# A three-phase decoder layer: order of weight splits and small loads at each phase start, and positions of two loop steps

**Trace summary.** One profiled execution on the slowest core, in us unless ns is written; L12 is line 12 of the kernel. 1 busy time (PEld: TensorE's weight loads), 2 busy tenths in 40 slices (PEclk: granted clock), 3 DMA queues, 4 the chain that ended last, 5 costly groups with the idle time before them and its releaser, 6 DMA issues. The chain is left out here.

```text
span 4566.9 us, 71571 instructions
## 1 busy us (share of the span) xinstructions
PE 4093.4 (90%) x24960; PEld 2777.1 (61%) x24960; DVE 3916.6 (86%) x5620; ACT 2375.8 (52%) x4702; POOL 3249.5 (71%) x1560
## 2 busy tenths in 40 slices
PE   4898889999889888859999995999999999999998
PEld 3666667666666666636666663555555555555554
DVE  4999999999999999947777776889898989898996
ACT  4666666666666666626555553334343434343443
POOL 2999999999999999933334343666666666666665
PEclk8999999999999999979999997999999999999999
DMA  3111111111111111122222224223222322232222
GB/s 109 47 49 41 50 44 49 43 47 50 52 43 51 52 52 47 47 79 84 75 103 83 106 77 155 93 88 102 89 97 89 98 91 97 89 100 93 97 90 73
DMA packets 96642, 344.46 MB, mean 75 GB/s; under 512 B 10051, under 2 KB 10819, under 8 KB 95045
## 3 DMA queue, kind: packets, MB, share of 16 engines
q1 hardware_dynamic: 96324, 340.16, 21.7%
HBM read 297.66 MB, written 42.47 MB: 74 GB/s over the span
## 5 line engine op out<-in xcount | busy, mean ns | idle before, releaser
L621 POOL TENSOR_TENSOR h<-u,b_all 128x1024 f32<-128x1024 f32 x512 | 1195.7, 2359 | 12.5 <-PE y_acc L328 12.5
L437 ACT ACTIVATE decay<-delta,a_neg 128x256 f32<-128x256 f32 x2048 | 853.2, 463 | 651.1 <-DVE h L552 522.2
L328 PE MATMUL y_acc<-h,ident 128*128 128x256 f32 x4096 | 989.3, 393 | 127.1 <-POOL h L630 86.5
L328 PEld LDWEIGHTS y_acc<-h,ident 128*128 128x128 f32 x4096 | 786.4, 196 | 291.6 <-POOL h L630 100.6
L545 DVE TENSOR_TENSOR_SCAN decay<-decay,h 128x1024 f32<-128x1024 f32 x320 | 730.9, 2284 | 26.1 <-ACT decay L437 26.1
L1952 POOL TENSOR_TENSOR act_w<-act_w 128x1024 f32<-128x1024 f32 x128 | 315.6, 2466 | 500.4 <-ACT act_w L1625 500.4
L1189 POOL TENSOR_TENSOR e<-e,inv 128x1024 f32<-128x1024 f32 x128 | 242.3, 1893 | 488.2 <-DVE inv L1069 488.2
L630 POOL TENSOR_TENSOR h<-h,c_all 128x1024 f32<-128x1024 f32 x192 | 464.9, 2421 | 80.6 <-DVE h L545 80.6
L40 PE MATMUL front<-x_t,w_in 128*128 128x256 f16 x3072 | 382.3, 285 | 108.6 <-DVE conv L497 63.2
L1942 POOL TENSOR_TENSOR ex<-exp_xy 128x2048 f32<-128x2048 f32 x128 | 466.5, 3644 | 1.2 <-issue 1.2
L545 DVE TENSOR_TENSOR_SCAN h<-decay,h 128x1024 f32<-128x1024 f32 x192 | 438.2, 2282 | 31.7 <-ACT decay L437 30.8
(11 more groups left out here) (190 smaller groups left out, 6904.5 us busy)
## 6 DMA issues: line engine op xcount, KB each, us to landing
w_ffn<-w_late_parts SPq DMA_DIRECT2D x128, 1024.0 KB, 5.0
b_all<-bc SPq DMA_DIRECT2D x64, 512.0 KB, 3.8
c_all<-bc SPq DMA_DIRECT2D x64, 512.0 KB, 4.6
piece<-in_w_late SPq DMA_DIRECT2D x32, 512.0 KB, 4.4
w_late_parts<-piece_parts SPq DMA_DIRECT2D x32, 512.0 KB, 3.0
x_stage<-in_x_t SPq DMA_DIRECT2D x16, 512.0 KB, 5.6
x_tok<-in_x_tok SPq DMA_DIRECT2D x16, 512.0 KB, 3.4
x<-x_tok SPq DMA_DIRECT2D x16, 512.0 KB, 2.7
```

Source lines behind the costliest of these rows:

```text
L328: mm = nc.tensor.matmul(y_acc[m // 2 % 2][:, m % 2, :], ident[:], h[:, h_slot(p, unit), s, :], start=False, stop=(unit % 8 == 7 and s == H ...
L437: last = nc.scalar.activation(decay[unit % NDECAY][:, s, :], delta[:, p, m, :], ACT.Exp, scale=a_neg[:, m, s0 + s:s0 + s + 1])
L621: nc.gpsimd.tensor_tensor(h[:, h_slot(p, unit)], ub, b_all[:, s0:s0 + HS, :], ALU.mult).then_inc(bu_ready, 1)
```

**Old kernel.**

- median of 3 runs: 4578.73 us (4569.02 to 4586.21)
- profiled execution: 4568.72 us, span 4566.9 us
- PE busy: 4093.4 us (90%)
- DVE (VectorE) busy: 3916.6 us (86%)
- ACT (ScalarE) busy: 2375.8 us (52%)
- POOL busy: 3249.5 us (71%)
- mamba phase: 0 to about 2003 us
- cross phase: about 2003 to 2797 us
- expert phase: from about 2797 us

**Task.**

```python
def reference(x, ctx, mask, ...):
    x = layernorm(x + mamba(x))              # selective scan, inner width 1024, 16 states
    x = layernorm(x + xattn(x, ctx, mask))   # 16 heads of 32, keys and values from ctx
    x = layernorm(x + ffn(x))                # dense silu FFN + 2048 experts, top 8 of 64 x 64 keys, 4 heads

def mamba(x):
    xc, z = split(x @ W_in)
    xc = silu(conv4(xc) + conv_b)            # causal, per channel
    dt, Bp, Cp = split(xc @ W_xproj)
    delta = softplus(dt @ W_dt + b_dt)
    h = exp(delta * A) * h + delta * Bp * xc     # scan over the 256 tokens, 16 states
    y = (h * Cp).sum(states) + xc * Dp
    return (y * silu(z)) @ W_out
```

**Modification.** At the mamba and the cross start the waits for all small loads, and the operations on these loads, go behind the weight splits on ScalarE and VectorE, and TensorE waits only where it uses what was loaded. In the cross phase each first product waits for the split of its own weight. In the expert phase the first transposed x is emptied ahead of the split of `w_query`. In the mamba loop VectorE's first gate goes from unit 15 to unit 13, and the two resets go from units 26 and 30 to units 28 and 31.

```diff
 mamba_phase, tensor
-            pe.wait_ge(w_loaded, 16 * 8)
             pe.wait_ge(w_lo, KD)
-            pe.wait_ge(set_up, N_SET_UP)
-            pe.wait_ge(y_skip, MI)
...
+                if kind == "xdbl":
+                    pe.wait_ge(w_loaded, 16 * 8)
+                    pe.wait_ge(set_up, N_SET_UP)
+                    pe.wait_ge(y_skip, MI)
                 make(kind, b, b % 2, i, front[bank])
 mamba_phase, scalar
-            act.wait_ge(w_loaded, 16 * 8)
-            nc.scalar.activation(a_neg[:], a_neg[:], ACT.Exp).then_inc(a_ready, 1)
-            act.wait_ge(a_ready, 2)
-            act.wait_ge(set_up, N_SET_UP)
...
             for c in range(KD):
                 act.wait_ge(win_loaded[c], 16)
                 nc.scalar.activation(w_in[:, 0, c], w_stage(c), ACT.Copy, scale=W_SCALE).then_inc(w_hi, 1)
+            act.wait_ge(w_loaded, 16 * 8)
+            nc.scalar.activation(a_neg[:], a_neg[:], ACT.Exp).then_inc(a_ready, 1)
             high_x(1, 1)
+            act.wait_ge(conv_step, 1)
...
+            act.wait_ge(a_ready, 2)
             for unit in range(2):
                 decays(0, 0, unit)
 mamba_phase, vector
-            dve.wait_ge(a_ready, 1)
-            nc.vector.tensor_scalar(a_neg[:], a_neg[:], -1.0, -1.0e-27, ALU.mult, ALU.min).then_inc(a_ready, 1)
-            dve.wait_ge(w_loaded, 16 * 8)
-            nc.vector.tensor_scalar(conv_w[:], conv_w[:], UNSCALE, None, ALU.mult).then_inc(conv_step, 1)
-            dve.wait_ge(conv_step, 1)
-            dve.wait_ge(set_up, N_SET_UP)
...
-
-            for m in range(MI):
-                nc.vector.tensor_scalar(skip[:, m, :], ident[:], d_skip[:, m:m + 1], None, ALU.mult).then_inc(y_skip, 1)
             low_x(0, 0)
-            low_x(1, 1)
             for c in range(KD):
                 dve.wait_ge(w_hi, c + 1)
                 nc.vector.scalar_tensor_tensor(out=w_in[:, 1, c], in0=w_stage(c), scalar=W_SCALE, in1=w_in[:, 0, c],
                                                op0=ALU.mult, op1=ALU.subtract).then_inc(w_lo, 1)
+            dve.wait_ge(w_loaded, 16 * 8)
+            nc.vector.tensor_scalar(conv_w[:], conv_w[:], UNSCALE, None, ALU.mult).then_inc(conv_step, 1)
+            dve.wait_ge(conv_step, 1)
+            dve.wait_ge(a_ready, 1)
+            nc.vector.tensor_scalar(a_neg[:], a_neg[:], -1.0, -1.0e-27, ALU.mult, ALU.min).then_inc(a_ready, 1)
+            dve.wait_ge(set_up, N_SET_UP)
+
+            for m in range(MI):
+                nc.vector.tensor_scalar(skip[:, m, :], ident[:], d_skip[:, m:m + 1], None, ALU.mult).then_inc(y_skip, 1)
+            low_x(1, 1)
...
-                    if unit in (15, 20, 30):
-                        gate(b, p, {15: 0, 20: 1, 30: 2}[unit])
+                    if unit in (13, 20, 30):
+                        gate(b, p, {13: 0, 20: 1, 30: 2}[unit])
...
-                    if unit in (26, 30) and ahead(b, 1):
-                        reset(b + 1, 1 - p, (unit - 26) // 4)
+                    if unit in (28, 31) and ahead(b, 1):
+                        reset(b + 1, 1 - p, (unit - 28) // 3)
                     scan(b, p, unit)
 cross_phase, tensor
-            pe.wait_ge(w_loaded, 16 * 5)
-            pe.wait_ge(split_lo, len(weights))
-            pe.wait_ge(set_up, 3)
...
+                if is_zero(b):
+                    pe.wait_ge(*{"xt": (set_up, 3), "k": (split_lo, 1), "v": (split_lo, 2), "q": (split_lo, 3),
+                                 "o": (split_lo, 4)}[kind])
 cross_phase, scalar: this wait goes behind the four high halves
-            act.wait_ge(w_loaded, 16 * 5)
...
+            act.wait_ge(w_loaded, 16 * 5)
 cross_phase, vector: these go behind the four low halves
-            dve.wait_ge(w_loaded, 16 * 5)
-
-            nc.vector.tensor_scalar(scale[:], mask[:], 0, float(HD) ** -0.5, ALU.not_equal, ALU.mult).then_inc(scale_ready, 1)
-            dve.wait_ge(scale_ready, 1)
...
 expert_phase, scalar
-            act.wait_ge(w_staged, 16)
-            nc.scalar.activation(w_query[:, 0].rearrange("p c n -> p (c n)"), ex[:, 0].rearrange("p h x y -> p (h x y)"),
-                                 ACT.Copy, scale=W_SCALE).then_inc(stage_hi, 1)
             for _, kind, _, i in first_plan:
...
                 if kind in ("xt", "q", "sim", "up", "reach"):
                     empty(kind, 0, 0, i)
+                if (kind, i) == ("xt", 0):
+                    act.wait_ge(w_staged, 16)
+                    nc.scalar.activation(w_query[:, 0].rearrange("p c n -> p (c n)"),
+                                         ex[:, 0].rearrange("p h x y -> p (h x y)"), ACT.Copy,
+                                         scale=W_SCALE).then_inc(stage_hi, 1)
 expert_phase, vector
-            for i in range(TT):
-                low_x(0, 0, i)
+            low_x(0, 0, 0)
             dve.wait_ge(stage_hi, 1)
             nc.vector.scalar_tensor_tensor(out=w_query[:, 1].rearrange("p c n -> p (c n)"),
...
+            low_x(0, 0, 1)
```

More of the change, by code:

```diff
@@ L1125, in _ @@
                 low_part(split_hi, n + 1, w[:, 1], w_stage[:, n], w[:, 0], split_lo, W_SCALE)
+            dve.wait_ge(w_loaded, 16 * 5)
+            nc.vector.tensor_scalar(scale[:], mask[:], 0, float(HD) ** -0.5, ALU.not_equal, ALU.mult).then_inc(scale_ready, 1)
+            dve.wait_ge(scale_ready, 1)
             for _, kind, off, i in groups:
```

**Predicted.** It took serial phase starts and a mamba loop with VectorE and POOL nearly always busy as the bounds. 21 + 14.5 + 3 + 25 = 63 us off 4578.7 gave about 4515; predicted 4517 us, range 4495 to 4548.

**Effect.** Faster: a run takes 0.73% less time than it did.

| | before | after |
|---|---|---|
| median | 4575.3 us (6 runs) | 4533.68 us (6 runs, 4526.63 to 4555.61) |
| ratio | 1 | 0.9927, 95% interval 0.9901 to 0.9953 |
| profiled execution's span | 4566.9 us | 4553.8 us |

The change makes the kernel 0.5 to 1.0% faster; the quotient of the two medians, 0.9909, lies in the same interval. The profiled execution of the changed kernel is the longest of its six, so its trace is read stage by stage, not by its total.

A forecast was written before the change was run, and what follows sets the result against it.

The forecast's parts named there:

- Mamba start: With w_in chunks split as they land, the first convolution copy starts at some 23 instead of 44.3: 21 us off.
- Cross start: k needs its own split alone; its copy comes at about 2022.6 instead of 2037.2: 14.5 us off.
- Expert start: ScalarE's first copy stood behind the split of w_query; the transposes move ahead of it: 3 us off.
- Resets: Mamba loop: VectorE's waits for u, mostly at unit 30, go one scan later; some 32 us, 25 taken in all.
- Gate at unit 13: Mamba loop: the gate precedes a scan that waited 1.34 us for decay in one batch, and may hide there.
- The strongest way to slower: Earlier gate waits for TensorE's sum of unit 7, 4.8 us in each of sixteen batches: 77 us, 4617 us; slower 0.03.

**Why the prediction was right in its time and wrong in the loop.**

The forecast was 4517 us, as the sum of 21 us at the mamba start, 14.5 at the cross start, 3 at the expert start and 25 in the mamba loop. Measured: 4533.68 us, ratio 0.9927 (0.9901 to 0.9953). That the time lies in the forecast range, which ended at 4548 us, is in part luck. By the traces the starts won 36.6 us and the loop lost 10.5 instead of winning 25; from the median before of 4575.3 this makes 4549 us. The rest lies inside what the executions of one kernel differ by (4526.63 to 4555.61 us for the changed one).

**Main cause of the gain: the weight splits no longer stand behind the wait for all the other loads of a phase start.** With the loop put back as it was and only the three starts changed, the kernel took 4547.68 us against 4580.76 on the same chip, ratio 0.9928 (0.9905 to 0.995); the traces give 20.5 + 13.8 + 2.3 = 36.6 us for the three starts, inside that interval (0.5 to 0.95% of 4580 are 23 to 44 us).

- *Mamba start, 21 us by the forecast.* The size was right: the first convolution copy starts 20.5 us earlier (23.82 instead of 44.32). The reading was that chunks of `w_in` that had landed were left lying until 20.27, and that everything behind the splits is one chain; the first chunk is now split at 6.89 us. One wait was another than forecast: the copy was to wait last for `conv_w` and the second x, but stood 1.34 us longer behind TensorE's first group.
- *Cross start, 14.5 us.* Right: 13.8 us. TensorE begins the product for k, the keys, after one split, and the copy of k waits for the last small load alone.
- *Expert start, 3 us.* 2.3 us: from the first x load to the first matmul into `reach_ps` 47.05 became 44.76 us.
- *Resets, most of 25 us.* Wrong. The forecast put VectorE's 24.7 us of waits for `u` in 1400 us down to the reset at unit 30, and held that one scan later `u` is there. In the kernel before, 20.2 of the 24.7 us belong to the reset of unit 6, which the change does not touch: 1.66 to 1.69 us in every batch of that window, 1.88 in the last. The reset of unit 14 waits for nothing, and the two that the change moves wait only in the last batch that has them (0.5 and 3.9 us); in the changed kernel that time comes back as 1.8 us at unit 31 and 4.0 at the next unit 6. With only these two resets put back, the period stayed at 119.44 us, and the wait was 25.1 us, against 23.9. The row of one reset was taken for another: all resets have one line number, and only the gate of unit 5 ahead of it tells which it was.
- *Gate at unit 13, hidden in a wait for decay of 1.34 us.* Half right. The gate itself waits for nothing (1.2 us in the first batch alone), and VectorE's waits for decay fell from 45.6 to 31.0 us in 1400. But it moves the next operation of VectorE, the low half of a coming x, by 0.58 us, and that operation then starts 0.34 us after POOL's product instead of ahead of it. It takes 3.10 us instead of 1.20, and the wait of 1.35 us for decay behind it is gone: 1.90 - 1.35 is 0.55 us a batch, and the period grew by 0.48. In one execution, the loop edits alone on the old starts moved the last mamba store from 2003.12 to 2013.26 us: 10 us lost where 25 were forecast as won. With the low half of x put ahead of the gate, the period fell to 118.36 us, 1.08 under the changed kernel, and the ratio to the kernel before was 0.9886 (0.9844 to 0.9928). That interval overlaps the changed kernel's, so the gain over it is shown by the period and not by the total.
- *TensorE's clock, not in the forecast.* Where the low half of x stands still, TensorE's granted clock is 0.94 in the loop instead of 0.97 (window of 500 to 1900 us); no wait of VectorE there ends on TensorE, so the loss is not put down to it. The cross phase, from its first to its last store, took 12.3 us more in the profiled execution, with the same code: four sequences there took some 51 us at a clock of about 0.93, where the kernel before has two, and the others 44 to 46 us at 1.00. Other runs with the same cross code have one, two and three.

The Trainium skill, on the page "SBUF — State Buffer", section "Who interferes with whom", says that a VectorE instruction with two inputs in SBUF contends with a GpSimd instruction that reads SBUF, as an exclusive lock in which issue order decides who stands still. The trace agrees: whichever of the two, VectorE's low half of x or POOL's (GpSimd's) product, began first ran at its own length (1.20 us, or 2.36 us), and the other ended about one own length behind it. Both inputs of the low half of x are SBUF tensors of the kernel. VectorE's own products by C have one input, decay, in PSUM, the other on-chip memory; all 235 of them between 500 and 1900 us took 1.22 to 1.23 us, though POOL was busy 1333 of these 1400 us.

The strongest way to slower, the gate standing still behind TensorE's sum for 4.8 us a batch, did not come: in the changed kernel the gate of unit 13 starts without a wait in fifteen of sixteen batches, and with the low half of x first in all.

**What to carry to other kernels.**

A wait for all loads at the head of a phase holds back work on those that landed early: put each wait at the first use of what it guards, look which load ends it (here the largest, counted among the small ones), and read the gain from the rows between the first landing and the last. A wait in a total may belong to one place in the program; where one line serves several, find it by its neighbours in the timeline before moving anything. A step moved into an idle gap shifts what follows it, so look at what the neighbour will then run beside.

**What the runs showed of the hardware.**

A shift of half a microsecond decided which of two engines stood still: VectorE's low half of x took 1.20 us when it began 0.16 us ahead of POOL's product and 3.10 us when it began 0.34 us behind it. The profile shows this as a longer instruction, not as a wait, so no list of waits names it. A second operation of POOL paid too: the `u` next in line took 2.26 us instead of 1.27.

The same 16 sequences with the same code took 646.0 to 667.75 us from the first to the last store of the cross phase, in steps: a sequence took 44.0 to 46.2 us at a granted TensorE clock of 1.00 (2.4 GHz), and 50.7 to 52.4 where the clock stood at 1.2 GHz for a part of it (mean 0.90 to 0.93).
